# A relational graph layer: the last two gathered groups summed behind the last weighing, and output blocks multiplied by stacked unit matrices

## The chip, the cores and the metric

The kernel runs on one core of a Trainium2 chip. The metric is device time in microseconds (us); a run's time is that of the core from launch to end. The profile covers the span from the first to the last instruction. Engines: TensorE (PE; PEld is its weight load), VectorE (DVE), ScalarE (ACT), GpSimd (POOL), SyncE (SP).

## What is computed

6250 nodes with 64 features, 200,000 edges sorted by target node, 16 relations with a 64x64 weight each. Every node's row is normalised and clipped at zero; every edge takes its source row through the weight of its relation; the results are summed by target and added to x.

```python
h = jnp.maximum(_layernorm(x, axis=-1), 0.0)
h_src = h[src]
for r in range(16):
    mask = edge_type_16 == r
    msg = msg + h_src * mask[:, None] @ weight[r]
out = x + segment_sum(msg, dst, num_segments=6250)
```

## The kernel before

**The edges in three kinds.** The first 5120 edges go an early way of their own. The next 125,440 go in 140 sorted runs, two to a pair, so 70 pairs (NPR): TensorE picks their source rows out of the normalised table in SBUF with 0/1 matrices (`gather`, L1457), ScalarE copies the rows out of PSUM (L752), and TensorE sums them by relation and target in windows of 17 targets (`sum_sorted`, L1475) into four PSUM banks `AGG` = 3, 4, 5, 7, columns 0 to 271. ScalarE copies these banks to SBUF once per pair (`take_sums`, L769). After two pairs TensorE multiplies the sums by the relations' weights (`weigh`, L1499 and L1502 for the few spilled rows), and VectorE adds the results to the accumulator (`add_weighed`, L1109).

**The gathered groups.** The remaining edges form 91 groups (NP) of up to 6 tiles of 128 edges. For these a table of all products of rows and relations stands in DRAM, and GpSimd fetches one row per edge with an indirect DMA per tile (L594), in the order of the groups, with the 35 fetches of spilled rows (L581) put in between by a plan made ahead. TensorE sums each group over its targets with a 0/1 matrix into a window of 32 targets (`sum_gathered`, L1511). The result stands in PSUM bank 4 behind the sorted sums and leaves PSUM in the same copy (`take_sums` waits for `s_sump`). A plan by estimated landing times (`place`) says in which pair a group is summed. The last pair, 69, has groups 87, 88, 89 and 90; 90 has three tiles, the first with 64 edges. `sum_at` (L95) says after which third of a pair's gather TensorE sums a group: 87 after the second third, 88, 89 and 90 after the last third. All of that stands in TensorE's queue ahead of the last `sum_sorted` and the last `weigh`.

**The end.** The accumulator `accT` has 128 partitions: the 64 features of two halves of the edges, one upon the other; its columns are nodes, 49 (NT) in a row for each output partition. VectorE's `last_sums` (L1204) adds the last pairs' results, the weighed windows straight from PSUM bank 3. All engines read a flag (`general_if_over`, L395) that says whether an overflow asks for another way of working, and branch around that code. VectorE's signal `s_done` (L1240) then lets TensorE transpose accT in 49 blocks of 128x128 (L1575), each with every 49th column as its stationary operand and a unit matrix as the moving one. Blocks go in groups of eight, two PSUM banks to a group, four groups in flight. VectorE adds the two halves and x in two passes of up to four blocks each (L1251): lower half plus x, then upper half plus that. Groups go to DRAM in turn from SP's and ScalarE's queues (`store_out`, L407).

What the steps of the change touch: `sum_at` L95, `summed_by` L196, `take_sums` L755, `last_sums` L1204, the output loop of VectorE L1242, `sum_gathered` L1505, the end of TensorE's stream L1531 to L1541 and its output loop L1570.

Of the kernel before, what the change touches and what calls it, by code (L numbers as in the profile page):

```python
# [11 lines left out]
ALU = mybir.AluOpType  # L12
ACT = mybir.ActivationFunctionType
AX = mybir.AxisListType.X
P = 128
# [14 lines left out]
def gnn_program(nc, x, src, dst, etype, weight, out):  # L30
    N, D = x.shape
    E = src.shape[0]
    R = weight.shape[0]
    NT = -(-N // P)
# [7 lines left out]
    NS, SJ, TP, SQ, SK, SW, GR = 140, 8, 112, 17, 3, 17, 4  # L42
# [4 lines left out]
    NPR, PT = NS // 2, 2 * SJ  # L47
# [3 lines left out]
    NGR = NS // GR  # L51
# [5 lines left out]
    KEYS = R * SW  # L57
# [7 lines left out]
    PJ, PW, PRING, PHOTS = 6, 32, 8, 6  # L65
    PEDGE = PJ * P
    NP = -(-(E - S_END) // PEDGE)
# [24 lines left out]


    weigh_at = 1
    sum_at = lambda n: (1, 2, 2, 2) if n == NPR - 1 else (1, 1, 1, 1)  # L95

    def sort_pair(n, c, ahead, at):

# [80 lines left out]
    for i in range(FETCHES):  # L179
        at = FIRST + EACH * i  # L180
# [12 lines left out]
    AGG = (3, 4, 5, 7)  # L193
    TARGETS = GR * 2 * SW
    TWIDE = KEYS + TARGETS
    summed_by = lambda n: sum(len(sums_in[i]) for i in range(n + 1))  # L196
    weighed_in = lambda n: n // 2 - 1 if n >= 2 and n % 2 == 0 else None
    adds_of = lambda n: GR * 2 * (weighed_in(n) is not None) + len(sums_in[n])
    EARLY = HT // 4
# [2 lines left out]
    def sum_place(m):  # L202
        at = KEYS + sums_in[place[m]].index(m) * PW
        return slice(at, at + PW)
# [25 lines left out]
    with ctx:  # L230
# [47 lines left out]
        idx_h, key_h = sb("idx_h", [P, HT], I32), sb("key_h", [P, HT])  # L278
        iota_early = sb("iota_early", [P, HKEYS], F16)
        res_h = sb("res_h", [P, 2, HT // 2 * HW])  # L280
        root = sb("root", [P, 1])
        excess = sb("excess", [P, 7])
        excess_max = sb("excess_max", [P, 1])
# [16 lines left out]
        at = 0  # L300
# [25 lines left out]
        for i, name in enumerate(("src_p", "typ_p", "dst_p")):  # L326
# [53 lines left out]
        s_rread, s_sread, s_scopy = sem("s_rread"), sem("s_sread"), sem("s_scopy")  # L380
        s_src_b, s_typ_b, s_dst_b, s_nat_b, s_turn_b, s_turned_b, s_base_b, s_row_b = (
            sem(f"s_{n}") for n in ("src_b", "typ_b", "dst_b", "nat_b", "turn_b", "turned_b", "base_b", "row_b"))
        s_done, s_oT, s_half, s_res = sem("s_done"), sem("s_oT"), sem("s_half"), sem("s_res")
        s_out = [sem("s_out_sp"), sem("s_out_act")]
        s_gpad, s_gld, s_gprep, s_gT, s_gE = (sem(f"s_{n}") for n in ("gpad", "gld", "gprep", "gT", "gE"))
        s_gix, s_goh, s_gmm, s_gadd = (sem(f"s_{n}") for n in ("gix", "goh", "gmm", "gadd"))
# [237 lines left out]
        def _(act):  # L624
# [130 lines left out]
            def take_sums(n):  # L755
                act.wait_ge(s_agg, (n + 1) * SQ)
                if n >= 2:
                    act.wait_ge(s_fl, n // 2)
                if summed_by(n):
                    act.wait_ge(s_sump, summed_by(n))  # L760
                if n >= 2 and added_by(n - 2):
                    act.wait_ge(s_add, added_by(n - 2))
                for a in range(WINS):
                    width = KEYS
                    if a == 0 and weighed_in(n) is not None:
                        width = TWIDE
                    if a == 1:
                        width = KEYS + len(sums_in[n]) * PW
                    act.copy(agg[:, n % 2 * WINS + a, 0:width], ps[AGG[a]][:, 0:width]).then_inc(s_aev, 1)  # L769

            for i, (n, c) in enumerate(STREAM):
# [25 lines left out]
        def _(dve):  # L797
# [315 lines left out]
            def bases_of(first, n):  # L1113
                _, bases = nc.values_load_multi_w_load_instructions(
                    base_row[0:1, first:first + n], engines=[dve.engine], min_val=0, max_val=N,
                    skip_runtime_bounds_check_because="the bases are clamped to it where they are made")
                return bases
# [23 lines left out]
            def add_sums(n):  # L1141

                if weighed_in(n) is not None:
                    dve.wait_ge(s_aev, WINS * n + 1)
                    yield from add_weighed(weighed_in(n), agg[:, n % 2 * WINS, KEYS:TWIDE])
                if sums_in[n]:
                    dve.wait_ge(s_aev, WINS * n + 2)
                    if sums_in[n][0] == 0:
                        dve.wait_ge(s_acc0, 8)
                        dve.wait_ge(s_row_p, 16)  # L1150
                    for m, base in zip(sums_in[n], bases_of(2 * NS + sums_in[n][0], len(sums_in[n]))):
                        rows = slice(0 if len(tiles_of(m)) > 1 else tiles_of(m)[0] % 2 * D, P)
                        yield from add(rows, base, PW, agg[rows, n % 2 * WINS + 1, sum_place(m)])

# [7 lines left out]
            for n in range(NPR):  # L1162
                ahead, sorting = n + 1 < NPR, n + 2 < NPR
                adds = add_sums(n - 2) if n >= 2 else iter(())
                if n < 4:
                    adds = itertools.chain(adds, add_early(n))
                if sorting:
                    sort_slots(n + 2)
                    sort_values(n + 2)
                    next(adds, None)  # L1170
                    if n + 3 < NPR:
                        sort_ranges(n + 3)
                        next(adds, None)
                if ahead:
                    for k in range(SK):
                        source_hots(n + 1, k)
                        next(adds, None)
                    key_hots(n + 1, 0)
                    next(adds, None)
                if n % 2 == 0:  # L1180
                    spilled_rows(n // 2)
                if ahead:
                    key_hots(n + 1, 1)
                    next(adds, None)
                for m in sums_in[n + 1] if ahead else ():
                    gathered_hots(m)
                    next(adds, None)
                if ahead:
                    key_hots(n + 1, 2)
                for _ in adds:  # L1190
                    pass
                last_supers(n)
                if n % 2 == 1 and sorting:
                    sort_spilled((n + 1) // 2)
                if n == NPR - 3:

                    step(dve.tensor_reduce(excess[:, 2:3], spill_rank[:, :, :, :].rearrange("p w c o -> p (w c o)"), AX, ALU.max))
                    step(dve.tensor_scalar(excess[:, 2:3], excess[:, 2:3], float(-XC), None, ALU.add))
                    dve.tensor_reduce(excess_max[:, :], excess[:, :], AX, ALU.max).then_inc(s_excess, 1)
                if n == NPR - 2:  # L1200
                    dve.wait_ge(s_excessT, 1)
                    step(dve.tensor_reduce(flag[:, :], ps[6][0:1, 0:P], AX, ALU.max))
                    dve.tensor_scalar(flag_int[:, :], flag[:, :], 0.0, None, ALU.max).then_inc(s_flag, 1)
            def last_sums(dve):  # L1204
                before_last = added[0]
                for _ in itertools.chain(add_sums(NPR - 2), add_sums(NPR - 1)):
                    pass
                dve.wait_ge(s_fl, NGR)
                for _ in add_weighed(NGR - 1, ps[AGG[0]][:, KEYS:TWIDE]):
                    pass  # L1210
                all_added, added[0] = added[0], before_last
                return all_added

# [27 lines left out]

            for g, (a, b) in enumerate(out_groups):  # L1242
                dve.wait_ge(s_oT, g + 1)
                for half in range(2):
                    for i in range(a, b, OB // 2):
                        n = min(b - i, OB // 2)
                        bank = ps[g % 4 * 2 + (i - a) // (OB // 2)][:, 0:n * P].rearrange("p (t h d) -> p t h d", h=2, d=D)
                        other = (x_sb, res)[half][:, i:i + n, :]
                        if half:
                            dve.wait_ge(s_half, 2 * g + 1 + (i > a))  # L1250
                        last = dve.tensor_tensor(res[:, i:i + n, :], bank[:, :, half, :], other, ALU.add)  # L1251
                        if half == 0:
                            last.then_inc(s_half, 1)
                last.then_inc(s_res, 1)

        @block.tensor
        def _(pe):
# [247 lines left out]
            def sum_gathered(m):  # L1505
                pe.wait_ge(s_hotp, m + 1)
                pe.wait_ge(s_gp[m % PRING], 16 * fetched(m))
                tiles = tiles_of(m)
                for j in tiles:
                    rows, half = rows_of(m, j), j % 2  # L1510
                    last = pe.matmul(ps[AGG[1]][half * D:(half + 1) * D, sum_place(m)], msg_p[rows, m % PRING, j, :],  # L1511
                                     hot_p[rows, m % PHOTS, j, :], start=False, stop=False)
                last.then_inc(s_sump, 1)

            for i, (n, c) in enumerate(STREAM):
# [23 lines left out]
                    turn_excess()  # L1539
            sum_sorted(*STREAM[-1])  # L1540
            weigh(NGR - 1)  # L1541

            def general(pe):
                pe.wait_ge(s_gprep, 1)
# [23 lines left out]
            general_if_over(pe, general)  # L1568
            pe.wait_ge(s_done, 1)
            for g, (a, b) in enumerate(out_groups):  # L1570
                if g >= 4:
                    pe.wait_ge(s_res, g - 3)
                for t in range(a, b):
                    bank, i = ps[g % 4 * 2 + (t - a) // (OB // 2)], (t - a) % (OB // 2)
                    last = pe.transpose(bank[:, i * P:(i + 1) * P], accT[:, t:t + (P - 1) * NT + 1:NT], ident[:, :])  # L1575
                last.then_inc(s_oT, 1)


# [13 lines left out]
```

## Time and profile before

| | us |
|---|---|
| median of 3 runs | 921.18 (920.87 to 927.0) |
| profiled execution | 922.6 |
| its span, first to last instruction | 920.7 |
| TensorE busy in the span | 839.9 |
| VectorE busy | 808.8 |
| GpSimd busy | 668.8 |
| mean granted TensorE clock | 0.976 |

The profile is one execution. Its own time lies 1.9 us above its span; what is read off its rows is a part of the span. Busy time of TensorE is modelled: matmuls overlap. A row of a timeline gives start, length, engine, line, operation and how many instructions are merged; a bracket gives the idle time ahead and what ended it.

### The profile page before, as it was taken

How to read it: one execution, taken by the hardware profiler on the slowest of the kernel's cores; microseconds unless marked ns; L12 is line 12 of the kernel's file. 1: busy time of each engine (PE TensorE's matmuls, PEld its weight loads, DVE VectorE, ACT ScalarE, POOL GpSimd, SP SyncE). 2: the span in 40 equal slices, each digit the busy share in tenths (PEclk: the TensorE clock that was granted, in tenths of full speed). 3: DMA queues.
4: the chain of work that ended last, by engine and by line, in shares of the span. 5: the costliest groups of instructions: out<-in, count | busy, mean ns of one | idle time of the engine just before them, and what ended most of it. 6: DMA issues, size and time to landing. Idle time of an engine off the chain costs nothing.

```text
span 920.7 us, 52644 instructions
## 1 busy us (share of the span) xinstructions
PE 839.9 (91%) x22178; PEld 705.3 (77%) x22178; DVE 808.8 (88%) x2851; ACT 489.1 (53%) x1481; POOL 668.8 (73%) x650
## 2 busy tenths in 40 slices
PE   3988888998999998999999999999999999999955
PEld 1444677887888887888888888888888888888845
DVE  7967589999999999989899999999998989999924
ACT  2897545555555554555555555555554555555520
POOL 7277477777777777777777777777777777777760
PEclk9999989999999999999999999999999999999977
DMA  8889622322223222222322333223332333233212
GB/s 258 341 313 369 213 75 77 79 76 75 78 76 81 77 77 77 77 77 78 77 77 78 93 85 78 77 77 82 89 86 57 93 81 80 76 79 77 76 27 70
DMA packets 43766, 96.41 MB, mean 105 GB/s; under 512 B 15806, under 2 KB 15928, under 8 KB 43530
## 3 DMA queue, kind: packets, MB, share of 16 engines
q1 hardware_dynamic: 22844, 70.58, 21.7%
q0 software_dynamic: 19776, 20.29, 12.6%
q8 instruction: 176, 2.88, 1.3%
q10 hardware_dynamic: 910, 2.16, 0.8%
q14 instruction: 60, 0.49, 0.2%
HBM read 63.78 MB, written 29.20 MB: 101 GB/s over the span
## 4 chain that ended last, share of the span: by engine, by line
PE 67%; DVE 14%; issue 6%; DMA 5%; POOL 4%; ACT 2%; SPq 1%; DVEq 1%; POOLq 0%; ACTq 0%
PE ps L1457 24%; PE ps L1475 20%; PE ps L1499 7%; DVE u L1092 5%; PE ps L1511 4%; POOL u L594 3%; PE ps L1285 3%; PE ps L1346 2%; DMA u<-rel_dram 2%; PE ps L1375 2%; DVE u L1081 1%; PE ps L1329 1%; DVE spill_hot L944 1%; PE ps L1335 1%; DMA table<-u 1%
## 5 line engine op out<-in xcount | busy, mean ns | idle before, releaser
L594 POOL DMA_INDIRECT u<-table,row_idx x543 | 569.1, 1048 | 174.3 <-issue 163.7
L752 ACT CAST u<-ps 128x384 bf16<-128x384 f32 (+1 forms) x630 | 275.4, 479 | 292.5 <-PE ps L1457 288.2
L1457 PE MATMUL ps<-parts,u 128*128 128x192 bf16 x3430 | 321.0, 247 | 0.1
L1457 PEld LDWEIGHTS ps<-parts,u 128*128 128x128 bf16 x3430 | 275.6, 98 | 13.8 <-issue 10.7
L1475 PE MATMUL ps<-u 32*64 32x272 bf16 (+1 forms) x14560 | 266.0, 278 | 9.4 <-issue 9.0
L1092 DVE TENSOR_SCALAR u<-iota_key,z_sb 128x272 bf16<-128x272 f16 x1190 | 261.5, 288 | 13.9 <-DVE win_x L989 7.6
L1475 PEld LDWEIGHTS ps<-u 32*64 32x64 bf16 x14560 | 205.6, 105 | 49.5 <-issue 31.8
L1081 DVE TENSOR_SCALAR u<-u,node_id 128x2048 bf16<-128x2048 f16 (+1 forms) x210 | 155.7, 767 | 20.5 <-DMA u<-rel_dram 17.8
L769 ACT COPY u<-ps 128x272 f32<-128x272 f32 (+3 forms) x280 | 94.0, 422 | 66.2 <-PE ps L1475 65.5
L1499 PE MATMUL ps<-u,w_cat 128*64 128x136 f32 x1120 | 82.2, 285 | 1.7 <-ACT u L769 1.5
L1109 DVE TENSOR_TENSOR accT<-accT,u 128x17 f32 (+1 forms) x363 | 61.0, 168 | 23.2 <-ACT u L769 14.8
L1499 PEld LDWEIGHTS ps<-u,w_cat 128*64 128x64 f32 x1120 | 70.1, 137 | 2.7 <-ACT u L769 1.9
L563 POOL DMA_INDIRECT u<-rows_dram,idx_h x40 | 43.9, 1098 | 27.7 <-DMA rows_dram<-h_sb 15.8
L1285 PE MATMUL ps<-w_cat,hT 64*128 64x512 f32 x196 | 61.1, 694 | 3.2 <-ACT u L663 3.1
L1511 PEld LDWEIGHTS ps<-u 128*64 128x64 f32 x1086 | 39.3, 140 | 26.4 <-issue 24.9
L1511 PE MATMUL ps<-u 128*64 128x32 f32 x1086 | 47.6, 228 | 12.3 <-DMA u<-table,row_idx 11.0
L663 ACT COPY u<-ps 128x512 f32<-128x512 f32 x98 | 51.0, 616 | 14.5 <-PE ps L1285 10.1
L672 ACT COPY z_sb<-ps 32x34 f32<-32x34 f32 x280 | 50.8, 182 | 10.4 <-PE ps L1346 4.6
L999 DVE TENSOR_TENSOR spreadv<-ranges,vals 128x544 f16<-128x544 f16 x70 | 50.2, 717 | 0.0
L581 POOL DMA_INDIRECT msg_x<-table,spill_row x35 | 35.6, 1019 | 16.4 <-issue 9.7
L944 DVE TENSOR_TENSOR spill_hot<-iota_slot,spill_rank 128x2048 f16<-128x2048 f16 x35 | 44.0, 1258 | 1.2
L950 DVE TENSOR_TENSOR ranks<-ps,ranges 128x272 f32<-128x272 f32 x70 | 30.1, 430 | 15.5 <-PE ps L1335 15.3
(159 smaller groups left out, 696.0 us busy)
## 6 DMA issues: line engine op xcount, KB each, us to landing
u<-rel_dram SPq DMA_DIRECT2D x70, 544.0 KB
table<-u SPq DMA_DIRECT2D x24, 1024.0 KB, 5.8
u<-table,row_idx POOLq DMA_INDIRECT x543
rel_dram<-rel_row SPq DMA_DIRECT2D x70, 4.2 KB
out<-h_sb SPq DMA_DIRECT2D x3, 224.0 KB
out<-h_sb ACTq DMA_DIRECT2D x3, 224.0 KB
u<-rows_dram,idx_h POOLq DMA_INDIRECT x40, 4.8
msg_x<-table,spill_row POOLq DMA_INDIRECT x35
```

Source lines behind the costliest of these rows:

```text
L594: pool.indirect_dma_start(out=msg_p[:, b, j, :], out_offset=None, in_=table, in_offset=bass.IndirectOffsetOnAxis(ap=row_idx[:, j, m:m + 1] ...
L752: act.copy(msg_s[:, u % MB, 0:width, :].rearrange("p q c -> p (q c)"), ps[gather_bank(u)][:, 0:width * ROW]).then_inc(s_gev, 1)
L769: act.copy(agg[:, n % 2 * WINS + a, 0:width], ps[AGG[a]][:, 0:width]).then_inc(s_aev, 1)
L944: return dve.tensor_tensor(there, places, mine, ALU.is_equal)
L1081: last = dve.tensor_scalar(hot[:, n % HRING, k, 0:there * P], bc[:, n % BCR, 0:there * P], node_id[:, k:k + 1], None, ALU.is_equal)
L1092: last = dve.tensor_scalar(khot[:, part % KR, i, :], iota_key[:, :], z_sb[:, n % 3, 1, q:q + 1], None, ALU.is_equal)
L1109: dve.tensor_tensor(here, here, of, ALU.add).then_inc(s_add, 1)
L1285: last = pe.matmul(bank[:, :], hT[t * D:(t + 1) * D, i % 2, :], w_cat[t * D:(t + 1) * D, half * R // 2:(half + 1) * R // 2, :].rearrange(" ...
L1457: last = pe.matmul(there, hot[:, n % HRING, t - q * SK, q * P:(q + 1) * P], parts[:, t, :], start=t == blocks[0], stop=t == blocks[-1])
L1475: last = pe.matmul(ps[AGG[a]][half * D:(half + 1) * D, keys], msg_s[rows, u % MB, q % 2, part * D:(part + 1) * D], khot[rows, chunk % KR, ...
L1499: last = pe.matmul(ps[AGG[0]][half * D:(half + 1) * D, KEYS:TWIDE], w_cat[:, r, :], agg[:, :, r * SW:(r + 1) * SW], start=first, stop=r >= ...
L1511: last = pe.matmul(ps[AGG[1]][half * D:(half + 1) * D, sum_place(m)], msg_p[rows, m % PRING, j, :], hot_p[rows, m % PHOTS, j, :], start=Fa ...
```

## The change

The last pair's groups 89 and 90 (`LATE` = 2) are no longer summed after its last third: `sum_at` names a third that does not exist. TensorE sums them behind the last weighing, into bank 5, and VectorE adds them straight from there after the weighed windows; the copy and the wait of `take_sums` leave them out. VectorE reads the base columns of the adds before it waits for the products. An output block is no longer transposed: accT's 128 columns stay the stationary operand, and the moving one is `both_halves`, two unit matrices of 64x64 one upon the other, so that the product is 128 nodes by 64 features with the halves already added. Eight blocks fill one bank, each of the seven groups has its own bank, and VectorE adds x to a group in one instruction.

```diff
-    sum_at = lambda n: (1, 2, 2, 2) if n == NPR - 1 else (1, 1, 1, 1)
+    sum_at = lambda n: (1, 2, 3, 3) if n == NPR - 1 else (1, 1, 1, 1)
...
-    summed_by = lambda n: sum(len(sums_in[i]) for i in range(n + 1))
+    LATE = len(sums_in[NPR - 1][2:])
+    evicted_sums = lambda n: len(sums_in[n]) - LATE * (n == NPR - 1)
+    summed_by = lambda n: sum(evicted_sums(i) for i in range(n + 1))
...
+        both_halves = res_h[:, 0, 0:D]
...
-                        width = KEYS + len(sums_in[n]) * PW
+                        width = KEYS + evicted_sums(n) * PW
...
                 if n == NPR - 3:
+                    dve.tensor_tensor(both_halves, ident[:, 0:D], ident[:, D:P], ALU.add)
...
+                first = [bases_of(2 * GR * (NGR - 1), GR)]
                 dve.wait_ge(s_fl, NGR)
-                for _ in add_weighed(NGR - 1, ps[AGG[0]][:, KEYS:TWIDE]):
-                    pass
+                for half in range(2):
+                    for i, base in enumerate(first[half]):
+                        at = KEYS + (half * GR + i) * SW
+                        for _ in add(slice(0, P), base, SW, ps[AGG[0]][:, at:at + SW]):
+                            pass
+                    if half == 0:
+                        first.append(bases_of(2 * GR * (NGR - 1) + GR, GR))
+                bases = bases_of(2 * NS + NP - LATE, LATE)
+                dve.wait_ge(s_sump, NP)
+                for m, base in zip(range(NP - LATE, NP), bases):
+                    rows = slice(0 if len(tiles_of(m)) > 1 else tiles_of(m)[0] % 2 * D, P)
+                    for _ in add(rows, base, PW, ps[AGG[2]][rows, sum_place(m)]):
+                        pass
...
             for g, (a, b) in enumerate(out_groups):
                 dve.wait_ge(s_oT, g + 1)
-                for half in range(2):
-                    for i in range(a, b, OB // 2):
-                        n = min(b - i, OB // 2)
-                        bank = ps[g % 4 * 2 + (i - a) // (OB // 2)][:, 0:n * P].rearrange("p (t h d) -> p t h d", h=2, d=D)
-                        other = (x_sb, res)[half][:, i:i + n, :]
-                        if half:
-                            dve.wait_ge(s_half, 2 * g + 1 + (i > a))
-                        last = dve.tensor_tensor(res[:, i:i + n, :], bank[:, :, half, :], other, ALU.add)
-                        if half == 0:
-                            last.then_inc(s_half, 1)
-                last.then_inc(s_res, 1)
+                bank = ps[g][:, 0:(b - a) * D].rearrange("p (t d) -> p t d", d=D)
+                dve.tensor_tensor(res[:, a:b, :], bank, x_sb[:, a:b, :], ALU.add).then_inc(s_res, 1)
...
-                tiles = tiles_of(m)
+                tiles, late = tiles_of(m), m >= NP - LATE
                 for j in tiles:
                     rows, half = rows_of(m, j), j % 2
-                    last = pe.matmul(ps[AGG[1]][half * D:(half + 1) * D, sum_place(m)], msg_p[rows, m % PRING, j, :],
-                                     hot_p[rows, m % PHOTS, j, :], start=False, stop=False)
+                    last = pe.matmul(ps[AGG[2 if late else 1]][half * D:(half + 1) * D, sum_place(m)], msg_p[rows, m % PRING, j, :],
+                                     hot_p[rows, m % PHOTS, j, :], start=late and j < tiles[0] + 2, stop=late and j >= PJ - 2)
...
             sum_sorted(*STREAM[-1])
             weigh(NGR - 1)
+            for m in sums_in[NPR - 1][2:]:
+                sum_gathered(m)
...
             for g, (a, b) in enumerate(out_groups):
-                if g >= 4:
-                    pe.wait_ge(s_res, g - 3)
                 for t in range(a, b):
-                    bank, i = ps[g % 4 * 2 + (t - a) // (OB // 2)], (t - a) % (OB // 2)
-                    last = pe.transpose(bank[:, i * P:(i + 1) * P], accT[:, t:t + (P - 1) * NT + 1:NT], ident[:, :])
+                    last = pe.matmul(ps[g][:, (t - a) * D:(t - a + 1) * D], accT[:, t:t + (P - 1) * NT + 1:NT], both_halves,
+                                     start=True, stop=True)
                 last.then_inc(s_oT, 1)
```

## Rows read from the trace of the kernel before

**Rows 1.** Chain that ended last, 860 us to the end, shares by line.

```profile
by line: POOL u L594 37.0%; issue 14.6%; DVE h_sb L1251 13.9%; PE ps L1499 5.6%; DMA u<-table,row_idx 4.0%; PE ps L1575 3.3%; POOL msg_x L581 3.2%; PE ps L1475 3.1%; DVE accT L1109 2.4%; POOLq L230 2.0%; ACT u L769 1.8%; PE ps L1511 1.2%; D
```

**Rows 2.** The same chain in order of time: start us, us, what.

```profile
879.95 0.51 POOLq L397
...
881.24 1.19 POOLq L230
...
893.97 2.41 DMA u<-table,row_idx
...
896.52 0.74 PE ps L1511 x6
897.26 1.91 PE ps L1475 x62
...
899.20 0.39 ACT u L769
...
900.61 2.08 PE ps L1499 x16
...
903.14 1.25 PE ps L1499 x13
...
904.42 0.35 DVEq L1114
...
904.91 0.18 DVE accT L1109
...
907.42 0.03 DVE excess_max L1240
...
907.50 2.00 PE ps L1575 x8
...
909.52 8.26 DVE h_sb L1251 x25
```

**Rows 3.** Timeline from 880 us: start us, us, engine, line, what, xcount, [idle before].

```profile
882.79 1.10 DVE L1109 TENSOR_TENSOR accT<-accT,u 128x17 f32 x4 [3.90 <-issue]
...
884.45 0.54 PE L1511 MATMUL ps<-u 128*64 128x32 f32 x12 [0.35 <-DMA u<-table,row_idx]
...
886.48 0.94 POOL L581 DMA_INDIRECT msg_x<-table,spill_row  x1 [0.31 <-issue]
...
892.76 0.86 PE L1511 MATMUL ps<-u 128*64 128x32 f32 x12 [7.77 <-DMA u<-table,row_idx]
...
916.90 0.74 DVE L1251 TENSOR_TENSOR h_sb<-ps,h_sb 128x256 f32<-128x256 f32 x2
```

**Rows 4.** Groups by shape: count, then busy us and mean ns of one.

```profile
L1511 PE MATMUL ps<-u 128*64 128x32 f32 x1084 | 47.3, 228 | 9.4 <-DMA u<-table,row_idx 8.1 <-issue 1.0
...
L1575 PE MATMUL ps<-ident,accT 128*128 128x128 f32 x49 | 7.5, 323 | 3.1 <-DVE excess_max L1240 3.1
...
L1251 DVE TENSOR_TENSOR h_sb<-ps,x_sb 128x256 f32<-128x256 f32 x12 | 4.5, 414 | 2.1 <-PE ps L1575 2.1
...
L1251 DVE TENSOR_TENSOR h_sb<-ps,x_sb 128x64 f32<-128x64 f32 x1 | 0.2, 210 | 0.0
```

**Rows 5.** Nested windows, weight loads of L1575 alone: window us, PEld busy (x), PEclk, DMA.

```profile
907.60:908.00 0.40, 0.40 (x3) 0.50 0.00 0
907.60:910.00 2.40, 2.40 (x13) 0.50 0.00 0
911.00:911.50 0.50, 0.50 (x6) 1.00 0.00 0
911.00:914.50 3.50, 3.50 (x30) 1.00 0.49 150
```

**Rows 6.** Timeline of the weight loads of L1315, packed columns.

```profile
257.29 0.51 PEld L1315 LDWEIGHTS ps<-ident,h_sb 12*112 12x112 f32 x8 [0.17 <-issue]
```

**Rows 7.** Windows: us, busy (x) of PE, PEld, DVE, ACT, POOL, then PEclk, DMA, GB/s.

```profile
893.00:896.50 3.50, 0.62 (x12) 0.49 (x11) 0.00 (x0) 0.00 (x0) 1.61 (x2) 0.50 0.15 28
896.50:903.60 7.10, 5.59 (x96) 4.92 (x98) 0.77 (x4) 1.36 (x4) 0.00 (x0) 0.50 0.02 5
...
907.10:910.40 3.30, 2.90 (x14) 2.90 (x15) 1.07 (x6) 0.00 (x0) 0.00 (x0) 0.50 0.00 0
```

More of the change, by code:

```diff
@@ L382, in gnn_program @@
             sem(f"s_{n}") for n in ("src_b", "typ_b", "dst_b", "nat_b", "turn_b", "turned_b", "base_b", "row_b"))
-        s_done, s_oT, s_half, s_res = sem("s_done"), sem("s_oT"), sem("s_half"), sem("s_res")
+        s_done, s_oT, s_res = sem("s_done"), sem("s_oT"), sem("s_res")
         s_out = [sem("s_out_sp"), sem("s_out_act")]
@@ L1150, in add_sums @@
                         dve.wait_ge(s_row_p, 16)
-                    for m, base in zip(sums_in[n], bases_of(2 * NS + sums_in[n][0], len(sums_in[n]))):
+                    for m, base in zip(sums_in[n], bases_of(2 * NS + sums_in[n][0], evicted_sums(n))):
                         rows = slice(0 if len(tiles_of(m)) > 1 else tiles_of(m)[0] % 2 * D, P)
```

## Prediction

> **What bounds the kernel now.** I read the chain that ended last, for the last 60 us only, since the diff touches nothing before the last pair. By line [rows 1], 37% of that stretch is GpSimd's gather at L594 and 14% VectorE's output adds at L1251. In order of time [rows 2] the chain is GpSimd issuing one gather after another, the last at 893.97, which lands 2.41 us later at 896.38; only then does TensorE multiply group 90 (896.52), then the last sorted sums (897.26), ScalarE copies the four banks (899.20), TensorE weighs (900.61 to 904.4), VectorE adds eight windows (904.91 on) and signals at 907.45; from 907.50 the output stage runs to 920.72. The timeline [rows 3] shows what waits behind that gather: TensorE has summed group 88 by 884.99, and then stands idle but for groups 89 and 90. Everything from 897.26 to 907.4 needs nothing of groups 89 and 90; program order alone puts it behind them. In the output stage VectorE is the limit: 25 adds without a break, 8.26 us, while TensorE is busy for 7.5 us of it [rows 4].
>
> **The late sums.** What is moved: 12 + 6 = 18 product instructions at L1511 (two for each fp32 product, 1084 for 542 tiles [rows 4]), no DMA; GpSimd's queue issues the same gathers in the same order, and SP's and ScalarE's queues get nothing new. Ahead of them now, from 884.99 on: the last sorted sums (1.93 at the clock of before, to 886.9), the four copies (1.4, from 899.20 to 900.61 today, so to 888.3), then the weighing, which needs the spilled rows that GpSimd issues at 886.48 [rows 3]; by the 2.41 us of [rows 2] they land at 888.9. The weighing takes 3.78 (900.61 to 904.39) to 892.7, its eight adds with their register loads 3.0 (904.42 to 907.45) to 895.8, the register load for the two late groups 0.35, to 896.2. Group 89 goes when it does now, about 892.76. So all of this ends 1.1 us before group 90's products do at 897.26: it has room, and that room is what it costs to be wrong here. ScalarE's copy of bank 4 has two groups fewer to take with it, beside the path.
>
> The new end of the chain: products of group 90 end at 897.26. VectorE waits for them with nothing behind it but the signal. Between the weighing's end and its first add lie 0.52 us today, 0.35 of them the register load, which now comes earlier: 0.17 left. Eight adds and one register load take 904.91 to 907.50 today, so an add is (2.59 - 0.35) / 8 = 0.28, and two wide ones 0.6 with the signal. TensorE could begin its output at 898.0. But on its own queue stands the read of the overflow flag and a branch, until now hidden behind the eight adds. The same sequence took GpSimd 1.29 us (879.95 to 881.24 [rows 2]) and VectorE up to 3.9 (the idle time ahead of 882.79 [rows 3], where the branch is also taken to far code). TensorE comes to it when it has handed out group 90's products, about 896.9. Nearest is GpSimd, which like TensorE skips one block: 898.2; with VectorE's price 900.8. I take 898.2 in place of 907.50: **-9.3 us**, between -6.7 and -9.5.
>
> **The output stage.** Removed: 49 transposes, 26 adds, the signals between their halves, and the waits of groups 4 to 6 for free banks. Added: 49 fp32 products with 64 moving columns, and 7 adds, the whole ones of 128x512. An add of 128x256 takes 0.414, one of 128x64 0.210 [rows 4], so 0.00106 per column, and 128x512 takes 0.414 + 256 x 0.00106 = 0.68. VectorE needs 0.68 a group, under what TensorE will need; TensorE becomes the limit.
>
> What TensorE will need hangs on the weight load. A transpose is one load and one matmul; every other fp32 product here is two loads and two matmuls. The stationary operand is the same as today, 128 columns of accT at steps of 49 floats, but now it is loaded 98 times instead of 49. The nested windows [rows 5] give the pace today: at a granted clock of 0.50 (1.2 GHz), 10 loads more in 2.0 us, 0.20 to 0.21 each with the ends counted; at 1.00 (2.4 GHz), 24 more in 3.0 us, 0.125. Twice the clock should have halved it, to 0.105; it stays at 0.125, so at the upper level something that does not follow the clock holds it. From above: 0.125 a load, clock or no clock, if that something is the strided read of the weights, since half the moving columns then save nothing. From below: the packed loads of L1315 (112 columns, 12 moving) run at (0.51 - 0.13) / 7 = 0.055 at 2.4 GHz [rows 6]. I take 0.125, the row of the very same operand, for both levels of the clock: at 1.2 GHz half a transpose's matmul is 0.105 and stays under it. The Trainium skill (TensorE: Matmul & The Clock Gate, "LDWEIGHTS (loading the stationary operand)") puts a load at its columns over 1.2 ns, whatever their layout: an estimate of 0.107 for 128. L1315 is at half of that and accT above it; by the rule the time would come out at 912.9 in place of 914.6.
>
> The sum: the last matmul of group 5 (the 96th) starts 95 x 0.125 = 11.88 after the first load, ends 0.25 later, its add takes 0.03 + 0.68: 12.84. Today group 5's last add ends at 916.90 + 0.74 = 917.64 [rows 3] and the span 3.08 later, two stores, their landing and the closing; group 6's one block is done inside that. Stores now come every 2.0 us instead of 1.3 (four of the 25 adds), so nothing new queues there. The stage is 12.84 + 3.08 = 15.9 against 13.2: **+2.7 us**. At the lower bound: 3.3 us at 1.2 GHz (as long as the stage's first stretch today [rows 7]) at 0.105, 31 instructions, then 64 at 0.055: 6.8 in place of 11.88, so -2.4.
>
> **The unit matrices.** One VectorE add of 128x64, 0.21 at most, near 866.5, into the result tile of the early sums, which is read long before. VectorE's delay there is covered by GpSimd's issue, the chain through the whole stretch; without cover it is 0.2.
>
> **Sum.** -9.3 + 2.7 = -6.6 us on a span of 920.7, so 914.1. The profiled execution took 922.6, 1.9 outside its span, and the median of the runs shown is 921.18; the same difference on the median gives **914.6**, 0.7% faster. One per cent, 9.2 us, is about what a measurement of this kernel can tell from no change.
>
> **Rivals.** *The loads are cheap (0.25).* The pace today is the matmul's own plus a small toll, and the half-wide matmuls run at 0.055 once the clock is up: 6.8 us instead of 11.88, 909.5. For it: two matmuls of 64 columns pass no more columns than one transpose of 128, and packed loads reach 0.055. Against: a toll on each instruction should stand on top of the pace at 1.2 GHz too, and twice 0.105 leaves none there. Under 0.098 an instruction the gain passes 1%.
>
> *The branch is dear (0.10).* TensorE's skip costs what VectorE's did: the output starts at 900.8, 917.2 in all. For it: 3.9 us in the row. Against: TensorE skips one block, as GpSimd does, where VectorE goes on to code of its own for that case.
>
> *The product follows the clock and the clock stays down (0.05).* Each product then costs two transposes at 1.2 GHz, 0.21 an instruction (15 loads in the 2.90 us up to 910.40, the last in part [rows 7]), so 95 x 0.21 = 20.0 in place of 11.88: 922.7, slower than before by 1.5. It decides from 0.195 an instruction, where the 6.6 are eaten. For it: TensorE is at 0.50 from 893 to 903.6 [rows 7] and does still less in the new order just ahead of the output. Against: today it rises after 910.4, when 2.9 us of transposes have run, and the output is denser than anything in that stretch. The Trainium skill (FP8 and Floating Point Precision, "TensorE Precision Notes") has a true fp32 product at four passes through the array: with half the columns that is twice a transpose if the transpose counts two, which is this rival's price and, at 2.4 GHz, my own.
>
> *Not what it says:* that the weighing is itself held, by the spilled rows or by its adds. It must lose over 1.1 us; only what passes that counts, within my own range.
>
> **How the numbers follow.** Forecast 0.60, cheap loads 0.25, dear branch 0.10, clock 0.05. The forecast's own spread is 912.7 to 916.3 (an instruction at 0.105, the half of today's at 1.2 GHz, to 0.135; a branch of up to 2 us). The range takes in the cheap loads at 909.5 and the dear branch at 917.2, each with 1 us for the landing of the last stores: 908.5 to 918.5. Faster by over 1% (under 912.0): most of the cheap loads and a sliver of the forecast, 0.25. Slower by over 1% (over 930.4): no case reaches it, 0.02. Within 1%: 0.73.
>
> **What the new profile would show.** Right: the weighing done by about 893, group 90's products still at 896.5, the first output load at 898 to 898.5; 98 loads of accT about 0.125 apart at the upper level and no more than that at the lower; seven output adds of about 0.68 with idle time ahead of each, released by TensorE; the span's end 3.1 after group 5's add. Wrong: loads at 0.06 to 0.10 apart (cheap), over 0.2 (clock), a gap over 1.5 us between VectorE's signal and the first output load (branch), or the first late add after 898 behind the eight weighed ones (order).

## The result, and the profile after

Over 20 runs each, the changed kernel took 927.58 us and the kernel before 925.64: a ratio of 1.0029, 95% interval 1.0015 to 1.0043. It is 0.3% slower, by an interval that leaves out no change, where 0.7% faster was forecast. The profiled execution has a span of 922.9 against 920.7.

The chain that ended last in the changed kernel, from 893 us (start us, us, what):

```profile
893.66 2.41 DMA u<-table,row_idx
...
896.21 0.77 PE ps L1517 x6
...
897.10 0.20 DVE accT L1112
...
897.61 0.03 DVE excess_max L1255
...
897.69 21.34 PE ps L1580 x96
919.03 0.02 issue
919.05 0.69 DVE h_sb L1260
```

Where [rows 2] has the sorted sums, ScalarE, the weighing and eight adds behind group 90's products, there are now two adds and the signal. Then one piece holds the rest: 21.34 us of TensorE at the products of the output, where VectorE's 8.26 us of adds stood.

The timeline of the same stretch:

```profile
885.03 1.07 PE L1481 MATMUL ps<-u 32*64 32x272 bf16 x64
...
886.39 1.31 ACT L772 COPY u<-ps 128x272 f32<-128x272 f32 x4 [2.43 <-PE ps L1481]
...
888.77 1.15 PE L1505 MATMUL ps<-u,w_cat 128*64 128x136 f32 x16 [2.66 <-issue]
...
891.20 1.08 DVE L1112 TENSOR_TENSOR accT<-accT,ps 128x17 f32 x4 [1.89 <-PE ps L1505]
...
892.43 0.54 PE L1517 MATMUL ps<-u 128*64 128x32 f32 x12 [1.39 <-DMA u<-table,row_idx]
892.62 1.09 DVE L1112 TENSOR_TENSOR accT<-accT,ps 128x17 f32 x4 [0.34 <-DVE accT L1112]
...
897.69 21.57 PEld L1580 LDWEIGHTS ps<-res_h,accT 128*128 128x128 f32 x98 [0.86 <-DVE excess_max L1255]
...
901.50 0.69 DVE L1260 TENSOR_TENSOR h_sb<-ps,x_sb 128x512 f32<-128x512 f32 x1 [3.88 <-PE ps L1580]
```

What [rows 2] shows waiting behind the last gather is done ahead of it: the last sorted sums at 885.03, the weighing from 888.77, its eight adds from 891.20 to 893.71, while group 89 is summed at 892.43. The output starts at 897.69 instead of 907.50, 9.8 us earlier. From there to the end it takes 922.9 - 897.7 = 25.2 us instead of 13.2. VectorE adds one group in 0.69 and waits 2.8 us for TensorE ahead of the next. The 98 loads stand (21.57 - 0.31) / 97 = 0.219 apart, with 0.31 for the last.

Nested windows of these loads, at two places (us, PEld busy (x), PEclk, DMA share, GB/s):

```profile
898.00:899.00 1.00, 1.00 (x6) 0.50 0.00 0
898.00:901.00 3.00, 3.00 (x15) 0.50 0.00 0
906.00:907.00 1.00, 1.00 (x6) 0.50 0.41 109
906.00:916.00 10.00, 10.00 (x47) 0.50 0.26 79
```

41 loads more in 9.0 us: 0.22. Beside [rows 5] two things are new: the pace has nearly doubled against the 0.125 at the upper level of the clock, and the granted clock stays at 0.50 to the end. Which of the two is the cause, the profile alone doesn't say.

### The profile page after: what moved, and what is told of

The parts are those of the page before. It is cut to its first block, busy times and chain, and to the rows that moved or that the text cites. A ratio compares the mean times of both kernels' runs of the same rounds, so it can differ in the third digit from the quotient of the medians.

```text
span 922.9 us, 52727 instructions
## 1 busy us (share of the span) xinstructions
PE 850.1 (92%) x22227; PEld 716.6 (78%) x22227; DVE 804.1 (87%) x2833; ACT 490.4 (53%) x1481; POOL 667.8 (72%) x650
## 4 chain that ended last, share of the span: by engine, by line
PE 67%; DVE 17%; issue 6%; DMA 5%; ACT 2%; POOL 1%; DVEq 1%; SPq 1%; ACTq 0%
PE ps L1463 22%; PE ps L1481 20%; DVE u L1095 7%; PE ps L1505 7%; PE ps L1517 4%; PE ps L1291 3%; PE ps L1580 2%; DVE u L1084 2%; PE ps L1352 2%; PE ps L1381 2%; DMA u<-rel_dram 2%; DVE spill_hot L947 2%; PE ps L1335 1%; DMA dst_h<-dst 1%; DMA table<-u 1%
```

## The experiments

The streams ahead of the output end at different times from run to run (the output starts between 896.4 and 901.9 with one and the same order of sums), so stages are compared from the first output load on, and times by their ratio to runs of the kernel before on the same chip. Where a span is given and no ratio, the kernel ran once, and what is read of it is the pace of its loads.

**The two parts alone.** The first run keeps the late sums and goes back to transposes and 26 adds; the second keeps the order of before and has the new output stage.

```diff
-    last = pe.matmul(ps[g][:, (t - a) * D:(t - a + 1) * D], accT[:, t:t + (P - 1) * NT + 1:NT], both_halves,
-                     start=True, stop=True)
+    last = pe.transpose(bank[:, i * P:(i + 1) * P], accT[:, t:t + (P - 1) * NT + 1:NT], ident[:, :])
```

> The late sums alone, with the transposes and 26 adds of before. In the changed kernel the output starts at 897.69 where it started at 907.50, and the stage from there to the end of the span takes 25.2 us where it took 13.2. Theory (the two parts are separate, the order gives 9.8 us and the products take 12.0 back): span 920.7 - 9.8 = 910.9, up to 912 if the transposes now run at the lower clock to the end (48 x 0.213 = 10.2 us for TensorE, about what VectorE needs); time 0.988 to 0.990 of before. Rival (TensorE's clock falls because the late order leaves it idle, and any output stage then takes twice as long): stage near 20, time within 0.5% of before.

Measured: 0.9903 of before, interval 0.9881 to 0.9925, span 909.8. The timeline of the late sums alone:

```profile
896.36 7.45 PEld L1592 LDWEIGHTS ps<-ident,accT 128*128 128x128 f32 x49 [0.93 <-DVE excess_max L1255]
...
898.39 0.76 DVE L1266 TENSOR_TENSOR h_sb<-ps,x_sb 128x256 f32<-128x256 f32 x2 [2.18 <-PE ps L1592]
```

The stage is 909.8 - 896.4 = 13.4 us, as before the change. The late order does not make an output stage long.

```diff
-    sum_at = lambda n: (1, 2, 3, 3) if n == NPR - 1 else (1, 1, 1, 1)
+    sum_at = lambda n: (1, 2, 2, 2) if n == NPR - 1 else (1, 1, 1, 1)
...
-            for m in sums_in[NPR - 1][2:]:
-                sum_gathered(m)
```

> The products and 7 adds alone, with the sums in the order of before. There TensorE weighs just ahead of the output and the granted clock is 1.00 from 903.7 to 907. Theory strided (an fp32 product loads the strided columns of accT in 0.219 whatever the clock): 98 x 0.219 = 21.5, stage 25.2, span 907.5 + 25.2 = 932.7, 1.013 of before. Theory clock (0.219 is only the pace at 1.2 GHz; at 2.4 GHz it would be 0.11 to 0.125, and the clock stays down in the changed kernel since TensorE was idle ahead of it): stage 16 to 19, span 923.5 to 926.5, 1.003 to 1.006.

Measured: 1.0139, interval 1.0114 to 1.0165, span 934.9. In its timeline the loads, and the first add:

```profile
909.72 21.57 PEld L1564 LDWEIGHTS ps<-res_h,accT 128*128 128x128 f32 x98 [3.39 <-DVE excess_max L1241]
...
913.53 0.69 DVE L1246 TENSOR_TENSOR h_sb<-ps,x_sb 128x512 f32<-128x512 f32 x1 [3.88 <-PE ps L1564]
```

The same 21.57 us, the same stage of 25.2. The parts add up: 0.9903 x 1.0139 = 1.0041, within the interval of the whole. One part gains a per cent, the other loses more.

**What holds the products: stride, clock or the load itself.** First the changed kernel with packed columns, neighbours in accT:

```diff
-    last = pe.matmul(ps[g][:, (t - a) * D:(t - a + 1) * D], accT[:, t:t + (P - 1) * NT + 1:NT], both_halves,
+    last = pe.matmul(ps[g][:, (t - a) * D:(t - a + 1) * D], accT[:, t * P:(t + 1) * P], both_halves,
                      start=True, stop=True)
```

> The changed kernel with 128 neighbouring columns of accT as a block's stationary operand in place of every 49th, so that the weights are read packed; the output rows are then those of other nodes. Theory strided: the pace of the products falls from 0.219 to that of the matmul, 0.107 at 1.2 GHz or under 0.06 at 2.4 GHz, stage 25.2 - 96 x 0.112 = 14.5 or less, span 912 or less. Theory in turn (128 columns loaded and 64 passed twice, one behind the other, 256 cycles at 1.2 GHz = 0.213, packed or not): pace stays at 0.21, span 922.

Measured: span 924.4, and the pace hardly moved. Windows of its loads:

```profile
901.00:902.00 1.00, 1.00 (x6) 0.50 0.00 0
901.00:915.00 14.00, 14.00 (x67) 0.50 0.19 57
```

61 in 13.0 us, 0.213. The stride alone, as I had put it, is not it: at 1.2 GHz a packed load takes nearly as long. Next, 128 moving columns instead of 64, in the late sums' kernel, with a single edit, the transpose into a product:

```diff
-    last = pe.transpose(bank[:, i * P:(i + 1) * P], accT[:, t:t + (P - 1) * NT + 1:NT], ident[:, :])
+    last = pe.matmul(bank[:, i * P:(i + 1) * P], accT[:, t:t + (P - 1) * NT + 1:NT], ident[:, :], start=True, stop=True)
```

> The late sums with the output stage of before, its transposes replaced by fp32 products with the same unit matrix of 128 columns (98 loads, 98 matmuls of 128 moving columns, 26 adds). Theory strided: the load sets the pace, 0.219 as with 64 moving columns, TensorE 21.5 us, span about 923. Theory in turn: 128 + 2 x 128 cycles, 0.32 at 1.2 GHz, TensorE 31 us, span about 932. Theory matmul (two columns' time for each moving column, loads hidden): 0.213 at 1.2 GHz, but then 64 columns should have taken 0.107, which they did not.

Measured: span 924.9. Windows of its loads:

```profile
899.50:900.00 0.50, 0.50 (x3) 0.50 0.14 33
899.50:903.00 3.50, 3.50 (x17) 0.50 0.02 5
905.00:906.00 1.00, 1.00 (x6) 1.00 0.78 238
905.00:915.00 10.00, 10.00 (x46) 1.00 0.26 80
```

Twice the moving columns, the same pace: load and matmul do not run in turn, and the load sets it. And here the granted clock rose to 1.00, without effect: 14 in 3.0 us below, 40 in 9.0 us above, 0.21 to 0.22 at both. The clock is not what makes the strided products slow. The same with packed columns:

```diff
-    last = pe.matmul(bank[:, i * P:(i + 1) * P], accT[:, t:t + (P - 1) * NT + 1:NT], ident[:, :], start=True, stop=True)
+    last = pe.matmul(bank[:, i * P:(i + 1) * P], accT[:, t * P:(t + 1) * P], ident[:, :], start=True, stop=True)
```

> The run with the wide product (128 moving columns, 98 loads), with 128 neighbouring columns of accT as the stationary operand; the output rows are those of other nodes. With the strided columns the pace was 0.220 at a granted clock of 0.50 and the same at 1.00; packed and narrow it was 0.2133 = 256 cycles of 1.2 GHz, where the clock never rose. Theory cycles (the load of an fp32 product takes two cycles for each of its 128 columns, a transpose's one; the stride only adds a floor in time): 0.213 until the clock rises, then 0.107 to 0.11; span about 8 us under the strided one's 924.9, so 915 to 918. Theory fixed (0.21 whatever the clock): 923 to 925.

Measured: span 915.3.

```profile
898.50:899.00 0.50, 0.50 (x4) 0.50 0.16 33
898.50:901.00 2.50, 2.50 (x13) 0.50 0.03 7
902.00:903.00 1.00, 1.00 (x11) 1.00 0.00 0
902.00:910.00 8.00, 8.00 (x74) 1.00 0.40 119
```

At 2.4 GHz 63 loads in 7.0 us, 0.111; at 1.2 GHz, from the longer window of the packed narrow run, 0.213: 256 cycles for 128 columns at 1.2 GHz, 267 at 2.4. So there are two floors. A packed load for an fp32 product goes with the clock, about two cycles a column; with columns 196 bytes apart it takes 0.22 whatever the clock. At 1.2 GHz the two nearly meet, which is why packing showed nothing there. At 2.4 GHz the wide matmul itself may be as long as the packed load, so 0.111 is a bound for the load from above.

**How far apart the columns may stand.** In the run with packed columns and 128 moving ones:

```diff
-    last = pe.matmul(bank[:, i * P:(i + 1) * P], accT[:, t * P:(t + 1) * P], ident[:, :], start=True, stop=True)
+    last = pe.matmul(bank[:, i * P:(i + 1) * P], accT[:, t * 64:t * 64 + 255:2], ident[:, :], start=True, stop=True)
```

> The wide product (98 loads of 128 columns, 128 moving) with columns of accT at steps of 2 floats, 8 bytes; the output rows are those of other nodes. Packed, the pace was 0.112 at 2.4 GHz and 0.213 at 1.2; at steps of 49 floats 0.220 at both. Theory line (a load reads two columns of one 16-byte line at no loss): 0.112 and 0.213, as packed, span near 915. Theory any step (whatever is not packed is read singly): 0.22, span near 924.

The next run has `accT[:, t * 112:t * 112 + 509:4]` there.

> The same at steps of 4 floats, 16 bytes. Theory line: each column is now in a line of its own, so 0.22 at both clocks, as at 49 floats, span near 924. Theory far (only the distance of 196 bytes costs): 0.112 at 2.4 GHz, span near 915.

Measured: spans 917.9 and 928.2. Windows of the loads at steps of 8 bytes:

```profile
905.00:906.00 1.00, 1.00 (x10) 1.00 0.57 158
905.00:912.00 7.00, 7.00 (x61) 1.00 0.40 120
```

and at steps of 16 bytes:

```profile
905.00:906.00 1.00, 1.00 (x5) 1.00 0.00 0
905.00:915.00 10.00, 10.00 (x44) 1.00 0.21 62
```

51 loads in 6.0 us, 0.118, nearly as packed; 39 in 9.0 us, 0.23, a little above the 0.22 of 196 bytes. The line theory holds and the other two fall: the step from 8 to 16 bytes is the dear one, and 196 bytes cost no more than 16. The Trainium skill (SBUF — State Buffer, "Specifications (TRN2)") gives cachelines of 16 bytes and asks for two hits in each for full bandwidth. These two runs agree.

**Fewer columns to a load.** In the changed kernel, one product of 128 nodes becomes two of 64:

```diff
-    last = pe.matmul(ps[g][:, (t - a) * D:(t - a + 1) * D], accT[:, t:t + (P - 1) * NT + 1:NT], both_halves,
-                     start=True, stop=True)
+    for low in range(0, P, P // 2):
+        nodes = accT[:, low * NT + t:(low + P // 2 - 1) * NT + t + 1:NT]
+        last = pe.matmul(ps[g][low:low + P // 2, (t - a) * D:(t - a + 1) * D], nodes, both_halves, start=True, stop=True)
```

> The changed kernel with each block's product cut into two: 64 nodes into PSUM partitions 0 to 63, 64 into 64 to 127, the same moving operand, 196 loads of 64 strided columns. Theory load by columns (0.219 / 128 = 1.7 ns a column, and two halves of the array load side by side, as L1517's halves start 0.007 apart): 98 pairs at 0.11, TensorE 10.8 us instead of 21.5, span 922.9 - 10.6 = 912, time 0.989 to 0.993 of before. Rival (one path for all loads, halves in turn): nothing gained, span 922 to 923, 1.003.

Measured: 0.992, interval 0.9895 to 0.9945, span 916.9. Its loads in the timeline:

```profile
901.86 11.17 PEld L1582 LDWEIGHTS ps<-res_h,accT 128*64 128x64 f32 x196 [0.86 <-DVE excess_max L1255]
...
903.98 0.69 DVE L1260 TENSOR_TENSOR h_sb<-ps,x_sb 128x512 f32<-128x512 f32 x1 [2.19 <-PE ps L1582]
```

(11.17 - 0.21) / 97 = 0.113 for a pair: half as many columns take half as long, and the two halves of the array load at the same time. The clock changes nothing here either: 71 loads in the 4.0 us up to 907.0 at 0.50, 53 in the 3.0 us up to 912.0 at 1.00, 0.113 for a pair at both. The stage shrinks from 25.2 to 916.9 - 901.9 = 15.0; the span came out above the 912 expected because this run's output started 4.2 us later than the changed kernel's profiled one. The same product, cut in two, makes the change faster than before. With four parts (`P // 4`):

> The same cut into four: 32 nodes into each quarter of the PSUM partitions, 392 loads of 32 strided columns. Theory load by columns: four loads side by side take 0.055, under the matmul's two cycles for each of 64 columns, 0.107 at 1.2 GHz and 0.053 at 2.4: TensorE 10.5 us with the clock down, 5.4 with it up; output stage 14.4 down to 9.4, span 912 down to 907, time 0.983 to 0.990 of before, level with or under the late sums alone (0.9903). Rival (one path, or the issue of 784 instructions at 0.02 each, 16 us): span 918 to 923, time 0.996 to 1.003.

Measured: 0.9934, interval 0.9914 to 0.9954, span 916.8. Its loads fall into three pieces in the timeline:

```profile
900.70 1.48 PEld L1582 LDWEIGHTS ps<-res_h,accT 128*32 128x32 f32 x55 [0.86 <-DVE excess_max L1255]
...
903.77 6.23 PEld L1582 LDWEIGHTS ps<-res_h,accT 128*32 128x32 f32 x256 [1.60 <-issue]
...
910.99 1.34 PEld L1582 LDWEIGHTS ps<-res_h,accT 128*32 128x32 f32 x81 [0.99 <-issue]
```

The middle piece runs at 6.23 / 64 = 0.097 for four loads, under half of 0.219. That is a mean over both levels of the clock, as windows of the loads show:

```profile
904.00:904.50 0.50, 0.50 (x24) 0.50 0.00 0
904.00:906.50 2.50, 2.50 (x100) 0.50 0.26 73
909.10:909.30 0.20, 0.20 (x21) 1.00 0.00 0
909.10:909.80 0.70, 0.70 (x55) 1.00 0.59 158
```

76 loads in 2.0 us below, 34 in 0.5 above: 0.105 and 0.059 for four. The strided load, which did not follow the clock, no longer sets the pace at the lower level; 0.105 is near the 0.107 that was expected of the matmul, two cycles for each of 64 moving columns at 1.2 GHz. But two stalls of 1.60 and 0.99, in which the engine waited for nothing that the profile shows, take back what that gives over the two columns: the stage is 916.8 - 900.7 = 16.1. They come with 784 instructions where the changed kernel has 196; what fills them was not tried.

**The clock at the start of the output.** In the best kernel so far, the late sums alone, the first transposes still ran at the lower level. Between groups 89 and 90 TensorE is given matmuls whose results nobody reads:

```diff
     sum_gathered(m)
+    if m < NP - 1:
+        for _ in range(18):
+            pe.matmul(ps[0][:, 0:ROW], hot[:, 0, 0, 0:P], parts[:, 0, :], start=True, stop=True)
```

> The late sums with the transposes of before, and 18 matmuls of 128x192 bf16 on TensorE between groups 89 and 90, into a bank that nothing reads, where it stands idle for 3.2 us. In the late sums alone the first 16 transposes ran at 0.213, 1.2 GHz, and 0.123 after the rise; VectorE began its first add 3.6 us after the first load of 16, 2.0 after the first of 8. Theory clock (the stage's start is paid by the low clock): the transposes run at 0.123 from the start, VectorE begins 0.8 us earlier and ends some 1 us earlier, stage 12.3 in place of 13.4, time 0.988 to 0.990 of before. Rival (the clock does not rise by it, or VectorE's 26 adds set the end anyway): stage 13.2 to 13.6, time 0.990. Slower than the late sums alone if the added work holds up group 90's products.

Measured: 0.9896, interval 0.987 to 0.9923, span 912.4.

```profile
896.16 1.66 PE L1561 MATMUL ps<-parts,u 128*128 128x192 bf16 x18
...
900.00 6.13 PEld L1595 LDWEIGHTS ps<-ident,accT 128*128 128x128 f32 x49 [0.84 <-DVE excess_max L1255]
...
901.29 0.76 DVE L1266 TENSOR_TENSOR h_sb<-ps,x_sb 128x256 f32<-128x256 f32 x2 [1.36 <-PE ps L1595]
```

49 loads at (6.13 - 0.22) / 48 = 0.123 from the first on, VectorE's first add 1.3 us after the first load instead of 2.0, stage 912.4 - 900.0 = 12.4 instead of 13.4. In the trace the clock is worth the 1 us that was expected; by time the two kernels can't be told apart. The clock was already at 1.00 when the added matmuls began (1.00 from 896.2 to 899.9), so they can at most have held it up: in the packed run with 128 moving columns, without them, it was 1.00 from 895.0 to 897.5 and 0.50 again at the output. That they held it rests on one profile. By their ratios both kernels beat the one before by 1% and the changed one by 1.3%.

## Why the prediction was wrong

*What bounds the end:* right. The last gather lands 2.41 us after its issue, as it did, and moving two groups behind the weighing takes sorted sums, copies, weighing and eight adds off the path. 9.3 us were forecast; the start of the output came 9.8 earlier, 9.5 counted from the issue of the last gather (893.66 instead of 893.97), and the late sums alone gained 0.97%.

*What goes ahead of the last gather:* right. The weighing ended by 891.2, not 892.7: its first 16 matmuls took 1.15 where [rows 2] has 2.08, at a granted clock of 1.00 (888.7 to 891.2) instead of 0.50 [rows 7]. The last weighed add ended 3.4 us before the first late one began. That much room is in part luck: by the forecast's own times it is 1.6, and in the nine other profiles with the late sums it was 0.8 to 2.1.

*TensorE's branch:* priced at 0.2 us (898.2 in place of 898.0), and it cost nothing that shows. The first output load came 0.05 after VectorE's signal, as in [rows 2], so the flag and the branch were done by then. The dear branch falls. The other 0.3 of the 0.5 us by which the output began ahead of the forecast is the earlier gather.

*VectorE's adds:* 0.69 for 0.68, and idle in between for TensorE, as forecast. The close behind group 5's add took 922.9 - 919.7 = 3.2 for 3.08.

*The price of a load:* the step that failed. "I take 0.125, the row of the very same operand, for both levels of the clock." It was the same operand in another kind of instruction. The transposes' loads of it come 0.123 apart at the upper level, the products' 0.22 apart at either. That is 95 x (0.219 - 0.125) = 8.9 us on the path; less the 0.5 at the start of the output, 914.1 + 8.9 - 0.5 = 922.5 for the 922.9 measured. Nearly the whole miss in the span is this term. In the time, 4.5 us more come from the base: the kernel before took 925.64 over 20 runs, not the 921.18 of the three from which 914.6 was reckoned. Stride was suspected rightly as something that does not follow the clock, but its price for a product is not its price for a transpose.

The trace of before had the warning in a row that I did not price. These are the loads of groups 88 and 89 in its timeline, six for each half of the array, the first at 2.4 GHz, the second at 1.2:

```profile
884.41 0.46 PEld L1511 LDWEIGHTS ps<-u 128*64 128x64 f32 x12 [0.60 <-issue]
...
892.73 0.75 PEld L1511 LDWEIGHTS ps<-u 128*64 128x64 f32 x12 [7.86 <-issue]
```

With some 0.2 for the last load itself, the second is 0.11 for 64 packed columns, about 130 cycles; with 0.14, the first is 0.06, about 150. Only 32 moving columns go with each. So the load takes about two cycles a column at the lower level and little more at the upper, if the halves load at the same time, as they do in the run with two halves. I read L1511 only for its count [rows 4] and took the packed price from L1315 [rows 6], which are transposes: 0.055 for 112 columns, about one cycle a column where a product takes two.

*The rivals:* the cheap loads fall, for the loads were dear. The clock rival came near in time (922.7, that is 922.2 of span) but not in mechanism, and that it came near is luck. The clock did stay down, and its pace of 0.21 is about what was measured; but the wide products kept that pace with the clock up. At the lower level the packed load, which follows the clock, and the strided one, which does not, nearly meet.

Beside that rival stood four passes for a true fp32 product (the Trainium skill, FP8 and Floating Point Precision, "TensorE Precision Notes"). The run with four parts fits: a part's product there is two matmuls, and matmuls of 64 moving columns, four side by side, follow each other at 0.105 at 1.2 GHz, two cycles a column. But the prediction miscounted with it: four passes of 64 columns are as many as two passes of 128, so one transpose and not two. The matmul was not what doubled; the load was.

The Trainium skill's estimate of 0.107 for a load of 128 columns (TensorE: Matmul & The Clock Gate, "LDWEIGHTS (loading the stationary operand)") is contradicted by 0.213 packed at 1.2 GHz and by 0.22 strided at both levels; only 0.111 packed at 2.4 GHz is near it.

*The range* of 908.5 to 918.5 ended below the result, also with the 4.5 us of the base added, because 0.135 was the dearest load that I let into the likeliest case; the case above it had 0.05 and lay outside the range. The bounds from the rows should have been wider: no row of before showed a strided load in a product.

## What to carry to other kernels

Price a matrix load from a row of the same kind of instruction, not of the same tensor: here an fp32 product loaded its packed stationary operand twice, at about two cycles a column each (0.213 for 128 at 1.2 GHz), and an fp32 transpose once, at about one (0.055 for 112 at 2.4). Trading transposes plus VectorE passes for products pays only if VectorE was the limit by more than that. Where products are kept, cutting the stationary operand into column groups that load side by side is the first thing to try: it took the stage from 25.2 us to 15.0 here, still more than the 13.4 of the transposes. When a change has two parts, run each alone before judging the whole: here a gain of 1.0% lay hidden under a loss of 1.4%.

## What the runs showed of the hardware

- A packed load of 128 columns for an fp32 product takes 0.213 at 1.2 GHz and at most 0.111 at 2.4.
- Loads for two column halves of the array run at the same time: a pair of 64 columns in 0.113, one of 128 in 0.219.
- Columns of a product's stationary operand 8 bytes apart load at 0.118 for 128 at 2.4 GHz, 16 bytes apart at 0.23, 196 bytes apart at 0.22. The last is 0.22 at 1.2 GHz too.
- TensorE's granted clock was at 0.50 in every window of the changed kernel's output, through unbroken loads with matmuls of 64 columns. With 128 moving columns at the same pace of 0.22 it rose between 903.0 and 905.0, and with 64 in two halves it was up from 908.0. What decides that was not tried, and it cost the strided products nothing.
